# A four-layer graph network on one core: type factors in the first loop, id scans a stage earlier, two heads on ScalarE, weights loaded a stage earlier

## The chip, the cores and the metric

The kernel runs on one core of a Trainium2 chip. The metric is the device time of one execution in microseconds (us); lower is better. Engines are named TensorE (PE in the trace, PEld its weight loads), VectorE (DVE), ScalarE (ACT), GpSimd (POOL) and SyncE (SP). A name ending in q is an engine's sequencer, which issues DMAs.

## The reference

10,000 nodes with 512 features, 5,000 edges sorted by destination, four residual graph layers. Each layer normalizes its input and applies relu first:

```
h = relu(layernorm(x)); x = x + L0(h)   # edge MLP 640->1280->1280, mean by destination, node MLP
h = relu(layernorm(x)); x = x + L1(h)   # attention, 8 heads of 64, then layernorm
h = relu(layernorm(x)); x = x + L2(h)   # normalized graph convolution, relu
h = relu(layernorm(x)); x = x + L3(h)   # 512->128->512, sums by destination
```

What the change touches is in L1 and in the loading of weights for L2 and L3:

```
e = leaky_relu(e_src + e_dst) * (1 + et_emb[edge_type]) * edge_weight   # per edge and head
e_max = zeros.at[dst].max(e);  e = exp(e - e_max[dst])
alpha = e / (e_sum[dst] + 1e-10);  out = zeros.at[dst].add(h_src * alpha)
```

## The kernel before

Edges lie in 40 tiles of 128 (127 new ones per tile, one repeated), four tiles to a group, ten groups. Nodes lie in 80 tiles, 20 groups. Each product in float32 is made of three matmuls on a high and a low part (`three`): ScalarE casts the high part, VectorE subtracts it from the raw value to get the low part. The program is a row of stages, each a function with its own semaphores, with a barrier of all engines between two stages. Within a stage every engine runs its own list of instructions in the order written; semaphores alone tie the lists together.

**prepare** folds two weight matrices (W2 times the lower part of W3) into W23, ten row blocks: TensorE makes a block (`fold_part`), ScalarE casts it to `W23h` (L284), VectorE subtracts to `W23l` (L395). Beside it VectorE builds, for a group of edges per block, one-hot matrices (`a_onehot`, L378) and their products with slot numbers (`a_rowed`, L382), which TensorE sums into a histogram behind the block (`places`, L475 and L476). VectorE's order in a block is: low part of the next W2 block (`split`), one-hots, `a_rowed`, then the wait for ScalarE's `W23h`, `W23l`, one row statistic of the first gathered rows (L400, which waits for all eight gathers), and a conversion of ids (`spread`). Eight blocks are a loop of four rounds with an even and an odd block (`b` 0 and 1); two more blocks follow, written out. Around the ninth block VectorE computes the edge factor `fac` = (1 + et_emb[type]) * weight for the later attention: for each of eight types a comparison `pick`, a product `term` with the type's row of the table, and a sum (L430 to L433), four types ahead of the block and four behind it.

**layer1_messages** makes each edge's message (x W, 8 heads of 64) and its attention logits, group by group. **layer1_sums** is the attention stage. Its head turns the logits so that 80 partitions (group, head) hold 512 edges each and takes the maximum over edges with one destination by scans (`tensor_tensor_scan`): it loads the edges' destination ids, compares neighbours (`same`), scans `same` forward and backward (`left`, `right`: does the run reach the row's edge), scans the logits both ways (`top`), carries over between rows, subtracts, lets ScalarE take the exponential and turns back. `head_matrix` (L1587, 1600 columns) marks edges that belong to a tile's first destination. Then 40 tiles follow: GpSimd multiplies a tile's message by its eight weights (`e_Y`, L1674), ScalarE casts it (`e_Yh`, L1663), VectorE makes the low part (`e_Yl`, L1725), TensorE sums by destination (`e_s`, L1796 to L1800; `e_c` for the tile's first destination, L1803 to L1807), and VectorE adds 1e-10 to the sum of weights (`e_den`, L1728), takes the reciprocal (L1730) and scales (`e_T`, L1732), which SP stores. `e_Y` has four buffers, the sums two. Ahead of the loop, SP also loads the first rows of the next stage.

**layer1_nodes** (the second node stage) gathers each node's sum (GpSimd, L1897), adds it to the node's features on TensorE (L2035, L2037), normalizes and writes x2; VectorE has most of its work. **layer2_edges** (the second edge stage) gathers x2 rows by source, 40 tiles (GpSimd, L2099; each waits for the fourth before it), masks the repeated row of a group (L2135, `mask`, which waits for the group's four gathers), sums by destination and stores T2. On the side, at its fifth tile ScalarE issues the loads of L2's and L3's weights (`load_weights`, L2071 to L2075, 1.8 MB), which are cast and split at tiles 16 to 20; from the sixteenth tile on it loads rows for the next stage.

Of the kernel before, what the change touches and what calls it, by code (L numbers as in the profile page):

```python
# [13 lines left out]
P = 128  # L14
# [128 lines left out]
def prepare(nc, core, a, keep, l0):  # L143
# [10 lines left out]
    onehot_ready, hist_read, hist_done = sem("a_onehot"), sem("a_hist_read"), sem("a_hist")  # L154
    count_ready, root_ready = sem("a_count"), sem("a_root")
# [7 lines left out]
    with ExitStack() as st:  # L163
# [52 lines left out]
        with nc.Block() as block:  # L216
# [105 lines left out]
            def _(dve):  # L322
# [48 lines left out]
                def body(it, b, more, stat=False, tail=False):  # L371
# [21 lines left out]
                    for h in range(2):  # L393
# [3 lines left out]
                                          ALU.subtract).then_inc(fold_lo, 1)  # L397
                    if stat:
                        dve.wait_ge(x_loaded, 16 * 2 * GROUP)
                        dve.bn_stats(stt["raw"][:, bass.ds(g, 1), :].rearrange("p o c -> p (o c)"),  # L400
                                     X8[:, bass.ds(g, 1), :].rearrange("p o f -> p (o f)")).then_inc(ln_step, 1)
# [23 lines left out]
                def factors(types):  # L425

                    if 0 in types:
                        step(dve.memset(fac, 1.0))
                    for k in types:
                        step(dve.tensor_scalar(pick[:, :], typ_i[:, :], float(k), None, ALU.is_equal))  # L430
                        step(dve.tensor_tensor(term[:, :, :], over(pick[:, :].unsqueeze(2), [P, ET, HEADS]),
                                               over(emb[:, k * HEADS:(k + 1) * HEADS].unsqueeze(1), [P, ET, HEADS]), ALU.mult))
                        step(dve.tensor_tensor(fac, fac, term[:, :, :], ALU.add))  # L433
                    if HEADS - 1 in types:
                        step(dve.tensor_tensor(fac, fac, over(wgt[:, :].unsqueeze(2), [P, ET, HEADS]), ALU.mult))
# [885 lines left out]
def layer1_messages(nc, core, a, keep, x1, msg, logit, match):  # L1321
# [3 lines left out]
    built = sem("d_built")  # L1325
    idx_staged, go = sem("d_idx"), sem("d_go")
# [8 lines left out]
    with ExitStack() as st:  # L1335
# [26 lines left out]
        with nc.Block() as block:  # L1362
            @block.sync
            def _(sp):
                sp.dma_start(Wraw[:, :, :], a["W1T"].rearrange("(k p) n -> p k n", p=P)).then_inc(w_loaded, 16)
                for q, n in enumerate(("L1_gnn_a_src", "L1_gnn_a_dst")):
                    sp.dma_start(vec[:, q, :], a[n].rearrange("(o h) d -> o (h d)", o=1).broadcast_to([P, F])).then_inc(v_loaded, 16)

# [90 lines left out]
            def _(dve):  # L1459
# [43 lines left out]
                split_on_dve(dve, projv[:, 1, :, :], Ah[:, :, :], Al[:, :, :], w_hi, 3, w_lo)  # L1503
                def body(r, b, following):
# [86 lines left out]
def layer1_sums(nc, core, a, keep, msg, logit, match, x1, T1, ahead):  # L1591

    sem = core.sem
    ids_loaded, same_ready, linked = sem("s_ids"), sem("s_same"), sem("s_linked")
# [4 lines left out]
    den_step, scaled, go = (sem("e_" + n) for n in ("denstep", "scaled", "go"))  # L1599
    stored = [sem(f"e_st{b}") for b in range(GROUP)]  # L1600
    next_loaded = sem("e_next")
    LW = (GW, GW + HEADS)
    RS = 2
    CH = EG * HEADS
    CW = GROUP * P
    with ExitStack() as st:
        sb = lambda n, s, d=F32: core.sb(st, "e_" + n, s, d)
        L, top = sb("L", [CH, CW]), sb("top", [CH, CW])
        ids = sb("ids", [CH, CW], I32)
        same = sb("same", [CH, CW + 1], U16)  # L1610
        left, right = sb("left", [CH, CW]), sb("right", [CH, CW])
# [7 lines left out]
        zeros = sb("zeros", [P, GW + HEADS])  # L1619
        heads = sb("heads", [P, ET, ET], F32R)  # L1620
        den, inv = sb("den", [P, HEADS]), sb("inv", [P, HEADS])
# [1314 lines left out]
```

## Time and profile before

| | before |
|---|---|
| runs | 2678.44, 2680.8, 2684.7 us; median 2680.8 |
| profiled execution | 2684.97 us, of it span 2683.2 us |
| busy share of the span | TensorE 88%, VectorE 57%, ScalarE 40%, GpSimd 29% |
| DMA | 323.27 MB, mean 120 GB/s |

The span runs from the first to the last instruction of the profiled execution. A row of a timeline gives start and duration in us, engine, source line, operation, output and input tiles with shapes, and in brackets the engine's idle time just before and who ended it. Times below are counted from the span's start.

### The profile page before, as it was taken

Reading aid. Unit: us, or ns where it says so; the run is one execution under the profiler, and the core shown is the slowest. Engines: PE = TensorE matmul, PEld = TensorE weight load, DVE = VectorE, ACT = ScalarE, POOL = GpSimd, SP = SyncE. Lnnn points to the kernel's source line nnn. Section 1 sums busy time; section 2 is a strip of 40 time slices with the busy share of each in tenths; the row PEclk is TensorE's granted clock in tenths of the full one; section 3 lists DMA queues with packets and bytes.
Section 4 is the critical chain, followed back from the end, with each engine's and each line's share of the span. In section 5 each row is a group of like instructions: output and inputs, shape, how many; then the busy total and the mean of one; then the engine's idle time right before and its main releaser. Section 6 shows DMA issues by size and latency. Waiting matters only on the chain. (4 is left out here: it accounts for less than half of the span.)

```text
span 2683.2 us, 39090 instructions
## 1 busy us (share of the span) xinstructions
PE 2366.9 (88%) x13331; PEld 2026.0 (76%) x13331; DVE 1523.1 (57%) x3032; ACT 1065.8 (40%) x1929; POOL 779.1 (29%) x665
## 2 busy tenths in 40 slices
PE   7889999999999899999999959977777368999666
PEld 7878898998889789999999948866333256777555
DVE  6733333232323466666666644449799666778654
ACT  2234333343433433333333326643577353333342
POOL 1001010100100111111111134416688445665575
PEclk9989999999999899999999979989988688999888
DMA  6101010100101323333332233423377584776553
GB/s 220 49 9 60 20 59 20 41 22 15 59 20 59 111 86 127 124 114 120 109 108 103 68 118 103 117 105 118 124 280 262 176 294 156 261 263 235 187 173 124
DMA packets 119715, 323.27 MB, mean 120 GB/s; under 512 B 26268, under 2 KB 39708, under 8 KB 102346
## 3 DMA queue, kind: packets, MB, share of 16 engines
q1 hardware_dynamic: 74962, 221.10, 22.7%
q0 software_dynamic: 41696, 95.08, 11.7%
q10 hardware_dynamic: 2976, 6.07, 0.8%
q8 instruction: 43, 0.70, 0.1%
q14 instruction: 38, 0.31, 0.0%
HBM read 240.62 MB, written 128.49 MB: 138 GB/s over the span
## 5 line engine op out<-in xcount | busy, mean ns | idle before, releaser
L137 PE MATMUL b_y_ps<-W23h,b_Rh 128*128 128x320 f32 x800 | 249.2, 311 | 0.0
L138 PE MATMUL b_y_ps<-W23l,b_Rh 128*128 128x320 f32 x800 | 246.0, 308 | 0.0
L139 PE MATMUL b_y_ps<-W23h,b_Rl 128*128 128x320 f32 x800 | 246.0, 308 | 0.0
L1064 POOL DMA_INDIRECT c_G<-T,c_idx x80 | 83.5, 1044 | 451.4 <-DVE c_U L1168 429.0
L137 PE MATMUL b_hid_ps<-b_hTh,W1h 128*128 128x512 f32 x500 | 201.1, 402 | 7.9 <-ACT b_Rh L668 7.9
L137 PE MATMUL c_u_ps<-W1h,c_hTh 128*128 128x320 f32 x640 | 201.2, 314 | 1.4 <-DVE c_U L1168 1.4
L139 PE MATMUL b_hid_ps<-b_hTh,W1l 128*128 128x512 f32 x500 | 199.9, 400 | 0.0
L138 PE MATMUL b_hid_ps<-b_hTl,W1h 128*128 128x512 f32 x500 | 199.8, 400 | 0.0
L766 DVE TENSOR_TENSOR b_Rl<-b_R,b_Rh 128x512 fp32r<-128x512 f32 x100 | 69.2, 692 | 226.8 <-ACT b_Rh L668 226.8
L138 PE MATMUL c_u_ps<-W1l,c_hTh 128*128 128x320 f32 x640 | 197.7, 309 | 0.0
L139 PE MATMUL c_u_ps<-W1h,c_hTl 128*128 128x320 f32 x640 | 197.7, 309 | 0.0
L608 POOL DMA_INDIRECT b_X<-in_x,b_idx x32 | 32.2, 1008 | 490.8 <-PE b_tp_ps L869 482.3
L137 PE MATMUL c_o_ps<-W1h,c_zh 128*128 128x512 f32 x400 | 162.9, 407 | 0.0
L1101 ACT ACTIVATE c_R<-c_tp_ps,c_b 128x512 f32<-128x512 f32 x100 | 69.0, 690 | 231.5 <-PE c_tp_ps L1255 231.5
L138 PE MATMUL c_o_ps<-W1l,c_zh 128*128 128x512 f32 x400 | 158.0, 395 | 0.0
L139 PE MATMUL c_o_ps<-W1h,c_zl 128*128 128x512 f32 x400 | 157.8, 395 | 0.0
L791 DVE TENSOR_TENSOR b_Yl<-b_y_ps,b_Yh 128x320 fp32r<-128x320 f32 x80 | 39.3, 491 | 202.8 <-ACT b_Yh L680 202.8
L138 PEld LDWEIGHTS b_y_ps<-W23l,b_Rh 128*128 128x128 f32 x800 | 150.1, 188 | 0.5
L137 PEld LDWEIGHTS b_y_ps<-W23h,b_Rh 128*128 128x128 f32 x800 | 150.0, 188 | 0.4
L139 PEld LDWEIGHTS b_y_ps<-W23h,b_Rl 128*128 128x128 f32 x800 | 149.9, 187 | 0.0
L667 ACT ACTIVATE b_R<-b_hid_ps,b 128x512 f32<-128x512 f32 x100 | 68.9, 689 | 184.0 <-PE b_hid_ps L139 173.5
L680 ACT CAST b_Yh<-b_y_ps 128x320 fp32r<-128x320 f32 x80 | 34.1, 427 | 249.4 <-PE b_y_ps L139 249.4
(423 smaller groups left out, 6869.5 us busy)
## 6 DMA issues: line engine op xcount, KB each, us to landing
n_X<-x SPq DMA_DIRECT2D x20, 1028.0 KB, 7.2
x<-c_XB SPq DMA_DIRECT2D x19, 1028.0 KB, 3.9
b_X<-in_x SPq DMA_DIRECT2D x19, 1024.0 KB, 5.2
c_XB<-in_x SPq DMA_DIRECT2D x19, 1024.0 KB, 5.4
x<-g_O SPq DMA_DIRECT2D x19, 1024.0 KB, 3.8
out<-g_B SPq DMA_DIRECT2D x19, 1024.0 KB, 4.8
x<-n_O SPq DMA_DIRECT2D x18, 1032.0 KB, 10.0
g_X<-x SPq DMA_DIRECT2D x16, 1032.0 KB, 6.8
```

The costliest lines, as they stand in the source:

```text
L137: pe.matmul(out, ah, bh, start=first, stop=False)
L138: pe.matmul(out, ah, bl, start=False, stop=False)
L139: return pe.matmul(out, al, bh, start=False, stop=last)
L608: pool.indirect_dma_start(X[:, i // GROUP, i % GROUP, :], None, a["x"][:, :], bass.IndirectOffsetOnAxis(idx[:, i:i + 1], 0), bounds_check= ...
L667: act.activation(R[:, :], hid[:, m % 2, :], ACT.Relu, bias=l0["b1"][:, m:m + 1]).then_inc(relu_ready, 1)
L680: act.copy(Yh[:, t % 2, h * HALF:(h + 1) * HALF], y[:, h, 0:HALF]).then_inc(y_hi, 1)
L766: dve.tensor_tensor(Rl[:, m, :], R[:, :], Rh[:, m, :].bitcast(F32), ALU.subtract).then_inc(hid_lo, 1)
L791: dve.tensor_tensor(Yl[:, t % 2, w], y[:, h, 0:HALF], Yh[:, t % 2, w].bitcast(F32), ALU.subtract).then_inc(y_out[h], 1)
L1064: pool.indirect_dma_start(G[:, i // GROUP, i % GROUP, :], None, T0[:, :], bass.IndirectOffsetOnAxis(idx[:, i:i + 1], 0), bounds_check=ROWS ...
L1101: act.activation(R[:, k % 2, :], tp[:, k % 2, :], ACT.Relu, bias=b3[:, c:c + 1]).then_inc(z_hi, 1)
```

## The change

Five things, in the order of the program:

- prepare: `factors` is replaced by `factor(it, b)`, one type per block of the loop, with the comparison against a column of `iota_f` (the block's number) instead of a constant. The setting of `fac` to 1 stands ahead of the loop, the product with the weight behind the ninth block. The row statistics move: none in an even block, two in an odd one.
- layer1_messages: the ids are loaded there by SP once two match blocks are built, into parts of the `rows` buffer that are no longer needed; VectorE compares and scans forward in the ninth group and backward in the tenth. In layer1_sums these go, and `head_matrix` moves behind the subtraction of the maximum.
- layer1_sums, loop: GpSimd multiplies six heads (384 columns), ScalarE two, one instruction of 64 columns each. 1e-10 is added by one more matmul per tile (a matrix of ones times a constant), and VectorE's add goes; `inv` gets two buffers.
- layer1_nodes: SP issues the weights' five loads at the stage's start.
- layer2_edges: cast, split and bias product of the weights stand at its head; the first group's mask is split into tile 0, tile 1 and the other two.

The core of the diff:

```diff
@@ prepare, VectorE
-                    if stat:
-                        dve.wait_ge(x_loaded, 16 * 2 * GROUP)
-                        dve.bn_stats(... g ...).then_inc(ln_step, 1)
+                    if stat and b == 1:
+                        dve.wait_ge(x_loaded, 16 * 2 * GROUP)
+                        for i in (0, 1):
+                            dve.bn_stats(... it * 2 + i ...).then_inc(ln_step, 1)
+                    if stat:
+                        factor(it, b)
...
+                def factor(it, b):
+                    g, done = it * 2 + b, it * 6 + 3 * b
+                    dve.wait_ge(small_loaded, 64)
+                    dve.tensor_tensor(pick[:, :], typ_i[:, :], over(iota_f[:, bass.ds(g, 1)], [P, ET]), ALU.is_equal).then_inc(fac_step, 1)
+                    dve.wait_ge(fac_step, done + 1)
+                    dve.tensor_tensor(term[:, :, :], over(pick[:, :].unsqueeze(2), [P, ET, HEADS]),
+                                      over(emb[:, bass.ds(g * HEADS, HEADS)].unsqueeze(1), [P, ET, HEADS]), ALU.mult).then_inc(fac_step, 1)
+                    dve.wait_ge(fac_step, done + 2)
+                    dve.tensor_tensor(fac, fac, term[:, :, :], ALU.add).then_inc(fac_step, 1)
+                    dve.wait_ge(fac_step, done + 3)
+                step(dve.memset(fac, 1.0))
...
-                dve.wait_ge(small_loaded, 64)
-                factors(range(HEADS // 2))
                 body(KH // 2 - 1, 0, True)
-                factors(range(HEADS // 2, HEADS))
+                step(dve.tensor_tensor(fac, fac, over(wgt[:, :].unsqueeze(2), [P, ET, HEADS]), ALU.mult))
@@ layer1_messages
+                sp.wait_ge(built, 2)
+                sp.dma_start(runs["ids"], ...).then_inc(ids_loaded, 16)
...
                     message(g, 2)
+                    if isinstance(r, int):
+                        compare_back() if b else compare()
@@ layer1_sums, ScalarE, GpSimd, VectorE, TensorE
+                        act.wait_ge(y_lo, t + 1)
+                        for h in range(PH, HEADS):
+                            act.activation(Y[:, j, 0, h * HD:(h + 1) * HD], msg[...],
+                                           ACT.Identity, scale=logit[:, j, h, bass.ds(g, 1)]).then_inc(headed, 1)
+                        act.wait_ge(headed, (t + 1) * (HEADS - PH))
                         act.wait_ge(weighed, t + 1)
...
-                        pool.tensor_tensor(Y[:, j, :, :]..., over(logit[:, j, :, bass.ds(g, 1)], [P, HEADS, HD]),
+                        pool.tensor_tensor(Y[:, j, :, 0:PH * HD]..., over(logit[:, j, 0:PH, bass.ds(g, 1)], [P, PH, HD]),
...
                 dve.tensor_tensor(L[:, :], L[:, :], top[:, :], ALU.subtract).then_inc(shifted, 1)
+                head_matrix(dve, keep, heads).then_inc(init, 1)
...
-                    dve.tensor_scalar(den[0:rows, :], acc[0:rows, 1, GW:GW + HEADS], 1e-10, None, ALU.add).then_inc(den_step, 1)
-                    dve.wait_ge(den_step, n * 2 + 1)
-                    dve.reciprocal(inv[0:rows, :], den[0:rows, :]).then_inc(den_step, 1)
+                    dve.reciprocal(inv[0:rows, :], acc[0:rows, 1, GW:GW + HEADS]).then_inc(den_step, 1)
...
-                        pe.matmul(share, own, Ph[:, j, :, g], start=True, stop=False)
+                        pe.matmul(share, one[:, :], small[:, :], start=True, stop=False)
+                        pe.matmul(share, own, Ph[:, j, :, g], start=False, stop=False)
@@ layer1_nodes, SP, at its start
+                sp.dma_start(Wraw, a["W2nT"].rearrange("(k p) n -> p k n", p=P)).then_inc(w_loaded, 16)
+                sp.dma_start(Wf, a["WfT"]).then_inc(w_loaded, 16)
+                ... bg, bf (broadcast), bias (broadcast)
@@ layer2_edges
-                    if t == GROUP:
-                        load_weights(act)
-                    if t == 4 * GROUP:
-                        split_on_act(act, Wraw, ahead["Wh"][:, :, :], w_loaded, 16 * 5, w_hi)
+                act.copy(ahead["Wh"][:, :, :], Wraw).then_inc(w_hi, 1)      # ahead of the first rows
...
+                dve.tensor_copy(bgw, over(bg, [P, P])).then_inc(wide, 1)
+                split_on_dve(dve, Wraw, ahead["Wh"][:, :, :], ahead["Wl"][:, :, :], w_hi, 1, w_lo)
+                mask_tile(0)
+                mask_tile(1)
+                split(0)
                 mask(0)
-                split(0)
                 split(1)
```

## Rows read from the trace of the kernel before

**Rows 1.** The page, busy time (share) and instructions of each engine.

```profile
PE 2366.9 (88%) x13331; PEld 2026.0 (76%) x13331; DVE 1523.1 (57%) x3032; ACT 1065.8 (40%) x1929; POOL 779.1 (29%) x665
```

**Rows 2.** Timeline of TensorE, its three long stalls in prepare.

```profile
46.52 0.21 PE L475 MATMUL a_hist_ps<-a_onehot 128*128 128x80 bf16 x1 [3.99 <-DVE a_rowed L382]
...
119.83 0.25 PE L475 MATMUL a_hist_ps<-a_onehot 128*128 128x80 bf16 x1 [5.11 <-DVE a_rowed L382]
...
131.73 0.25 PE L475 MATMUL a_hist_ps<-a_onehot 128*128 128x80 bf16 x1 [5.07 <-DVE a_rowed L382]
```

**Rows 3.** Timeline of ScalarE in prepare: second, third and eighth block's cast.

```profile
42.65 0.75 ACT L284 CAST W23h<-a_fold_ps 128x320 f32 x2 [7.58 <-PE a_fold_ps L139]
...
57.89 0.76 ACT L284 CAST W23h<-a_fold_ps 128x320 f32 x2 [13.33 <-PE a_fold_ps L139]
...
105.35 0.76 ACT L284 CAST W23h<-a_fold_ps 128x320 f32 x2 [7.57 <-PE a_fold_ps L139]
```

**Rows 4.** Timeline of VectorE in prepare.

```profile
40.15 0.69 DVE L400 BATCH_NORM_STATS2 ax_raw<-b_X  x1 [5.52 <-DMA b_X<-in_x,src]
...
105.94 0.89 DVE L395 TENSOR_TENSOR W23l<-a_fold_ps,W23h 128x320 f32 x2 [2.44 <-ACT W23h L284]
...
109.09 0.33 DVE L428 MEMSET fac<- 128x320 f32 x1
...
114.54 1.49 DVE L338 TENSOR_TENSOR a_W2l<-a_W2m,a_W2h 128x1280 fp32r<-128x1280 f32 x1
```

**Rows 5.** Timeline of VectorE at the end of the message stage.

```profile
1772.17 1.29 DVE L1466 TENSOR_TENSOR d_hTl<-d_tp_ps,d_hTh 128x512 fp32r<-128x512 f32 x2 [3.46 <-ACT d_hTh L1416]
...
1792.68 0.43 DVE L1471 COPY msg<-d_m_ps 128x260 f32<-128x260 f32 x1 [4.63 <-PE d_m_ps L139]
```

**Rows 6.** Timelines of ScalarE and VectorE, head of the attention stage.

```profile
1794.75 1.28 ACT L1651 ACT_TABLE_LOAD   x1 [1.69 <-PEq L104]
1796.15 0.56 ACT L1653 COPY e_L<-e_turn_ps 80x512 f32<-80x512 f32 x1
...
1795.13 1.76 DVE L1587 TENSOR_TENSOR e_heads<-heads,dstk 128x1600 fp32r<-128x1600 int32 x1
...
1798.46 0.69 DVE L1688 TENSOR_TENSOR e_same<-e_ids 80x511 uint16<-80x511 int32 x1 [1.56 <-DMA e_ids<-in_dst_flat]
...
1801.44 1.19 DVE L1694 TENSOR_TENSOR_SCAN e_top<-e_same,e_L 80x512 f32<-80x512 uint16 x1
...
1811.08 0.49 DVE L1717 COPY logit<-e_back_ps 128x320 f32<-128x320 f32 x1 [1.55 <-PE e_back_ps L1777]
```

**Rows 7.** Timelines of GpSimd, VectorE and ScalarE in the attention loop.

```profile
1842.42 1.06 POOL L1674 TENSOR_TENSOR e_Y<-msg,logit 128x512 f32 x1 [0.83 <-DVE e_Yl L1725]
1844.32 1.06 POOL L1674 TENSOR_TENSOR e_Y<-msg,logit 128x512 f32 x1 [0.83 <-DVE e_Yl L1725]
...
1843.09 0.94 DVE L1725 TENSOR_TENSOR e_Yl<-e_Y,e_Yh 128x512 fp32r<-128x512 f32 x1
1843.95 0.15 DVE L1728 TENSOR_SCALAR e_den<-e_s_ps 128x8 f32<-128x8 f32 x1
1844.14 0.20 DVE L1730 RECIPROCAL e_inv<-e_den 128x8 f32<-128x8 f32 x1
...
1887.91 0.68 DVE L1725 TENSOR_TENSOR e_Yl<-e_Y,e_Yh 128x512 fp32r<-128x512 f32 x1
...
1842.90 0.62 ACT L1663 CAST e_Yh<-e_Y 128x512 fp32r<-128x512 f32 x1 [1.26 <-PE e_c_ps L1807]
```

**Rows 8.** Timelines of ScalarE and TensorE, start of the second node stage.

```profile
1896.11 1.28 ACT L1921 ACTIVATE n_D<-ident,has 128x128 f32<-128x128 f32 x4 [11.06 <-PEq L104]
...
1903.72 2.07 PE L2035 MATMUL n_z_ps<-n_G,n_D 128*128 128x512 f32 x2 [11.57 <-DMA n_G<-T,slot]
```

**Rows 9.** Second edge stage: GpSimd's timeline; engines' busy time, TensorE clock, DMA share, GB/s.

```profile
2139.12 1.00 POOL L2099 DMA_INDIRECT f_X<-x,src  x1 [3.35 <-DMA f_X<-x,src]
...
2135.00:2145.00 10.00, 5.64 (x33) 4.60 (x34) 5.97 (x11) 6.39 (x11) 5.03 (x5) 0.87 1.02 348
```

More of the change, by code:

```diff
@@ L423, in _ @@
                 fac = keep["fac"][:, :, :]
[L425 to L435, printed above, removed]
+                def factor(it, b):
[9 more added lines that the diff above has]
+                step(dve.memset(fac, 1.0))
                 with dve.Fori(0, KH // 2 - 1) as it:
@@ L1503, in _, with compare, compare_back @@
                 split_on_dve(dve, projv[:, 1, :, :], Ah[:, :, :], Al[:, :, :], w_hi, 3, w_lo)
+                def compare():
+                    CW, same, ids = GROUP * P, runs["same"], runs["ids"]
+                    dve.memset(same[:, 0:1], 1).then_inc(same_ready, 1)
+                    dve.memset(same[:, CW:CW + 1], 1).then_inc(same_ready, 1)
+                    dve.wait_ge(ids_loaded, 16)
+                    dve.tensor_tensor(same[:, 1:CW], ids[:, 1:CW], ids[:, 0:CW - 1], ALU.is_equal).then_inc(same_ready, 1)
+                    dve.wait_ge(same_ready, 3)
+                    on = same[:, 0:CW]
+                    dve.tensor_tensor_scan(runs["left"], on, on, 1.0, ALU.mult, ALU.mult).then_inc(same_ready, 1)
+                def compare_back():
+                    CW = GROUP * P
+                    on_back = runs["same"][:, CW:0:-1]
+                    dve.tensor_tensor_scan(runs["right"][:, ::-1], on_back, on_back, 1.0, ALU.mult, ALU.mult).then_inc(same_ready, 1)
                 def body(r, b, following):
@@ L1608, in layer1_sums @@
         L, top = sb("L", [CH, CW]), sb("top", [CH, CW])
-        ids = sb("ids", [CH, CW], I32)
-        same = sb("same", [CH, CW + 1], U16)
-        left, right = sb("left", [CH, CW]), sb("right", [CH, CW])
+        same, left, right = runs["same"], runs["left"], runs["right"]
         rows = sb("rows", [1, 4 * CH])
@@ L1782, in _ @@
                 pe.sem_inc(scaled, RS)
-                pe.wait_ge(init, 4)
+                pe.wait_ge(init, 3)
                 for h in range(2):
                     pe.matmul(c[0:ET, h, 0:LW[h]], zeros[:, 0:ET], zeros[:, 0:LW[h]], start=True, stop=False)
+                pe.wait_ge(small_step, 5)
+                pe.matmul(c[0:ET, 1, GW:GW + HEADS], one[:, 0:ET], small[:, :], start=False, stop=False)
                 pe.wait_ge(p_lo, 1)
+                pe.wait_ge(init, 4)
                 for g in range(EG):
@@ L2854, in program @@
                     logit = core.sb(w, "logit", [P, GROUP, HEADS, EG])
-                    core.run(layer1_messages, a, keep, x1, msg, logit, match)
+                    rows = keep["rows"][0:EG * HEADS, :]
+                    CW = GROUP * P
+                    runs = {"ids": rows[:, 0:2 * CW].bitcast(I32), "same": rows[:, 2 * CW:3 * CW + 1],
+                            "left": rows[:, 4 * CW:6 * CW].bitcast(F32), "right": rows[:, 6 * CW:8 * CW].bitcast(F32)}
+                    core.run(layer1_messages, a, keep, x1, msg, logit, match, runs)
                     ahead = {"X": core.sb(after, "n_X", [P, 4, GROUP, XV], side="right"),
@@ L2859, in program @@
                              "beta": core.sb(after, "n_beta", [P, F], side="right")}
-                    core.run(layer1_sums, a, keep, msg, logit, match, x1, T1, ahead)
+                    core.run(layer1_sums, a, keep, msg, logit, match, x1, T1, ahead, runs)
             if stop_after >= 4:
-                core.run(layer1_nodes, a, keep, x1, T1, x2, ahead)
+                G, bias = core.sb(m, "g_G", [P, 2, GROUP, F + 2]), core.sb(m, "g_bias", [P, F])
+                spare = G[:, :, :, :].rearrange("p b j f -> p (b j f)")
+                weights, wide = KF * F, (KF + 2) * F
+                vectors = (spare[:, 0:weights].rearrange("p (k n) -> p k n", n=F), spare[:, weights:weights + F],
+                           spare[:, weights + F:wide], spare[:, wide:wide + P], spare[:, wide + P:wide + P + 1])
+                core.run(layer1_nodes, a, keep, x1, T1, x2, ahead, vectors, bias)
             after.close()
```

107 lines of the change are left out of this document (52 added, 55 removed).

## The prediction

> **What bounds the kernel now.** I read the page's busy table first: TensorE is busy for 88% of the span [rows 1], so over most of the kernel a saving on another engine buys nothing. The change touches four places where that may not hold, so I read each by its own timeline. In the first stage (prepare) TensorE has three long stalls, 3.99, 5.11 and 5.07 us, all on VectorE's `a_rowed` [rows 2]: there VectorE sets the time. In the attention stage (layer1_sums) the head is a chain of VectorE scans [rows 6], and in its tile loop VectorE's instructions follow each other without idle time while GpSimd waits for them [rows 7]. The second edge stage (layer2_edges) waits for gathers with all DMA engines busy [rows 9]. Barriers separate the stages, so what one gains the next does not give back, and I add the stages up.
>
> **Type factors inside the first loop.** The loop first: from W23h at 57.89 to W23h at 105.35 five blocks take 9.49 us each, but the step from 42.65 to 57.89 takes 15.24, so 5.75 us are lost once [rows 3]. The cause is VectorE's first row statistic, which waits 5.52 us until the gathered rows land at 40.15 [rows 4]; `a_rowed` of the next block is behind it in program order, hence the stall at 46.52 [rows 2]. After the change the even block has no statistic, and the odd block takes two, behind the W23h at 42.65, when the rows are there. In its place the even block waits for four small loads, of which the trace shows no landing; they are issued ahead of the loop's own weights on the same queue, so I take them as landed (rival b). Gain 5.75.
>
> Added per block is one type: pick, product, sum. Memset and four types take 109.09 to 114.54 = 5.45, without the memset (0.33) 5.12, one type 1.28 [rows 4]. VectorE idles 2.44 per block until W23h [rows 4], but TensorE needs `a_rowed` at its block's end, about when W23h is cast (105.35), 0.59 before VectorE starts (105.94) [rows 3, 4]; cover 1.85. Even blocks shift by 1.28-0.69 (the statistic's time), odd ones by 1.28+0.69 = 1.97 [rows 4]. So three odd blocks overrun by 0.12: +0.35. Bounds: 0, and 1.5 if the computed addresses cost 0.4 a block more. The memset goes ahead of the loop, into the wait that ended at 40.15.
>
> Behind the loop TensorE's second and third stall are both on VectorE [rows 2], which works from 105.94 on. Removed from this chain: memset and four types (5.45), then the other four (the same instructions, 5.12). Added: the last loop block's 1.97. Net 8.6. TensorE was waiting 5.11 and 5.07 at these points [rows 2], so the second stall shrinks to 5.11-5.45+1.97 = 1.6 and the third to about zero; VectorE stays the one waited for. The tail behind is VectorE work that does not change. Stage: -5.75+0.35-8.6 = -14.0 us; bounds -8 (the small loads late, the stall stays) and -16 (TensorE, stalling less, is through with the tail's matmuls sooner).
>
> **Id scans.** In the message stage VectorE gets, in group 8, a compare and one scan: 0.69, and by the stretch from 1798.46 to 1801.44 that holds the compare and both scans, 1.15 per scan [rows 6]; 1.9 with two small memsets, where it idles 3.46. In group 9 it gets one scan, where it idles 4.63 [rows 5]. Cost nothing; without that cover 3.1. The ids' load goes on SP, whose queue is empty by then.
>
> The attention stage's head loses these, its wait for the ids (1.56) and the heads matrix. The first scan that stays starts at 1801.44; its input is copied by ScalarE from 1796.15 for 0.56, so it can start at 1796.75 [rows 6]: -4.69. The new constants (two memsets, two copies, one subtract) take the time of the heads matrix, 1.76 from 1795.13, and no more [rows 6]. The heads matrix comes back ahead of the probabilities' copy, where VectorE idles 1.55 [rows 6]: 1.76-1.55, with its start +0.25. Net -4.45; bounds -4.7 and -3.
>
> **The attention loop.** Period 1.90 (GpSimd at 1842.42 and 1844.32). VectorE: low part 0.94 (from 1843.09), add of 1e-10 at 1843.95, reciprocal at 1844.14, so the add holds 0.19 of the chain; without GpSimd beside it the low part takes 0.68 [rows 7]. GpSimd's 1.06 for 512 columns becomes 0.80 for 384, in proportion. It starts 0.3 behind the low part's end (1844.03 to 1844.32) and overlaps the next low part by 0.39 (1843.09 to 1843.48), which stretches it by 0.26. With 0.26 less of GpSimd and 0.19 less of VectorE in between, 0.32 of overlap remain, a stretch of 0.21. Period 1.90-0.19-0.05 = 1.66.
>
> The Trainium skill (SBUF — State Buffer, Who interferes with whom) says that a VectorE instruction with two SBUF inputs and a reading GpSimd instruction lock each other out whole. By it the period is GpSimd's wait, its run and the low part's rest, 0.3+0.80+0.54 = 1.64, and removing the add alone would be worth nothing.
>
> I take 0.25 a tile. Some 31 tiles run at the steady period: -7.75. Five at the end have no GpSimd beside them and lose only the add: -0.95. The start, where buffers fill, two tiles' worth: -0.5. Loop -9.2. TensorE gets one matmul of 8 columns per tile, hidden as it waits for VectorE. ScalarE gets two scaled copies of 64 columns; four of 128 columns take 1.28 [rows 8], so at most 0.32 each, with the cast (0.62, 1.26 idle before it [rows 7]) 1.26 to 1.4 of 1.66. Bounds of the loop: -1 (ScalarE's added instructions make it the pace) and -12.
>
> **Weights loaded by the second node stage.** Five loads, 1.8 MB, go on SP's queue at that stage's start; SP's next load there waits for the first group anyway. They meet GpSimd's gathers, whose landing starts TensorE at 1903.72 after 11.57 idle [rows 8]. In the edge stage the same 1.8 MB beside gathers stopped GpSimd for 3.35 [rows 9], with stores running too; here there are none. Bounds 0 and 3.8; I take +1.5, nearer to 0 as most of the load is over when the group's last gather is issued. I let it stand as a delay of the stage.
>
> The Trainium skill (DMA: Bandwidth & Descriptors, Queues, rings and completion order) says that a DMA engine takes turns between its queues by packets. By that a gather waits for a packet or two and not for the load: some 0.5 instead of 1.5.
>
> In the edge stage those bytes go. All DMA engines are busy (share 1.02) at 348 GB/s, and 1.8 MB / 348 GB/s = 5.2 us; the direct trace is the stop of 3.35 [rows 9]. I take -5.2; bounds -3.3 and -7. The weights' cast and subtract move to the stage's head, where ScalarE and VectorE wait for the first rows. Masking the first two tiles alone starts them earlier, but the second group's mask stands before the first output, so that gains nothing.
>
> **Sum.** -14.0-4.45-9.2+1.5-5.2 = -31.35 us. The profiled execution took 2684.97 (span 2683.2 and 1.8 around it), so 2653.6; the median of the runs shown is 2680.8, 4.2 less, so 2649.
>
> **Rivals.** (a) The attention loop keeps its period: GpSimd's time does not fall with its columns, or ScalarE becomes the pace at 1.9. For: ScalarE's instructions per tile go from one to three, with two more waits. Against: 1.4 of 1.66 us. Lost 9.2: 2658. (b) The first loop keeps its stall, the small loads being late, or the added type is not covered: lost 5.75, 2655. For: the cover of the odd blocks is overspent by 0.12. Against: a loss of that size needs 2 us more in each of three odd blocks. (c) More than summed: the first stage at -16 (-2), no delay in the node stage (-1.5), the edge stage at -7 (-1.8): 2644. (d) Slower: ScalarE loads a function table at each change between scaled copy and cast in the attention loop, two of 1.28 [rows 6] per tile; 2.56+1.3 = 3.9 us a tile, 40x(3.9-1.9) = +80 in place of -9.2, so 2649+9+80 = 2738. It decides from two loads per tile; one gives 2.6 a tile and 2686. Against: the node stage does four scaled copies in 1.28 without a load between [rows 8]. (e) Nothing comes of it, each part lying beside other work: 2681; against it stand the three stalls.
>
> **Chances.** Forecast 0.55, (a) 0.15, (b) 0.12, (c) 0.13, (d) 0.03, (e) 0.02. The likeliest gives 2649. The range takes in (a), (b), (c) and some scatter of the runs: 2640 to 2662. A measurement can tell about 0.2% (5.4 us) from no change; faster 0.95, same 0.02, slower 0.03.
>
> **What would show it.** First stage: W23h in steps of 9.5 throughout, stalls behind the loop of 1.6 and about 0. Attention head: the first scan 2.0 us behind ScalarE's table load (1794.75) and not 6.7. Loop: GpSimd 0.80, low part near 0.9, period 1.66, no table load. Node stage: TensorE's first matmul 9.1 us behind ScalarE's first instruction and not 7.6. Edge stage: no stop of 3.35 at GpSimd's fifteenth gather, and 5 us less in all. The forecast is wrong if a period stays, or if VectorE idles where I have it as the chain.

## The result, and the profile after

The changed kernel takes 2667.2 us (median of 5 runs, 2663.5 to 2673.7) against 2680.8 before: a ratio of 0.9947 with a 95% interval of 0.9936 to 0.9958. It is faster, as forecast, but by 13.6 us; 31.8 had been predicted, and 2667.2 lies above the range of 2640 to 2662. The profiled execution after took 2665.81 us (span 2664.1), 19.2 less than the one before, which lies 4.2 above its median while the one after lies 1.4 below. By these two the parts can be compared.

| Stretch, in the two profiled executions | before | after | difference | forecast |
|---|---|---|---|---|
| prepare: start of the next stage | 147.6 | 134.7 | -12.9 | -14.0 |
| message stage and what precedes it | | | -0.2 | 0 |
| attention head: table load to first low part | 19.5 | 14.9 | -4.6 | -4.45 |
| attention loop: first low part to last `e_T` | 79.07 | 69.87 | -9.2 | -9.2 |
| second node stage: ScalarE's first `n_D` to the end of the last 512-column `n_O` | 212.8 | 222.9 | **+10.2** | +1.5 |
| second edge stage: first `f_c` to last `f_T` | 92.8 | 92.9 | **+0.1** | -5.2 |
| the last two stages | | | -2.6 | 0 |

The busy line of the page after, TensorE's stalls on `a_rowed` in prepare, and ScalarE and VectorE at the attention head:

```profile
PE 2373.3 (89%) x13372; PEld 2029.8 (76%) x13372; DVE 1521.9 (57%) x2998; ACT 1084.7 (41%) x2009; POOL 774.6 (29%) x665
...
52.70 0.21 PE L478 MATMUL a_hist_ps<-a_onehot 128*128 128x80 bf16 x1 [0.62 <-DVE a_rowed L383]
...
113.75 0.21 PE L478 MATMUL a_hist_ps<-a_onehot 128*128 128x80 bf16 x1 [2.46 <-DVE a_rowed L383]
120.55 0.21 PE L478 MATMUL a_hist_ps<-a_onehot 128*128 128x80 bf16 x1 [2.43 <-DVE a_rowed L383]
...
1781.62 1.28 ACT L1674 ACT_TABLE_LOAD   x1 [1.69 <-PEq L104]
1783.75 1.22 DVE L1722 TENSOR_TENSOR_SCAN e_top<-rows,e_L 80x512 f32<-80x512 uint16 x1
```

Of the stalls of 3.99, 5.11 and 5.07 us [rows 2] the first is gone and the other two are halved; three blocks of the loop now wait 0.6 each (the first line and two like it, of 0.57 and 0.56). The scan starts 2.1 us behind the table load and no longer 6.7 [rows 6].

The node stage: first n_D and n_z (ScalarE, TensorE), then VectorE's sum n_O beside GpSimd's add of beta, at the stage's start and near its end:

```profile
1869.19 0.98 ACT L1958 ACTIVATE n_D<-ident,has 128x128 f32<-128x128 f32 x3 [10.03 <-PEq L104]
1879.38 1.22 PE L2072 MATMUL n_z_ps<-n_G,n_D 128*128 128x512 f32 x1 [13.96 <-DMA n_G<-T,slot]
...
1894.00 0.75 DVE L2026 SCALAR_TENSOR_TENSOR n_O<-n_W,nz_rstd,n_X 128x512 f32<-128x512 f32 x1
1894.67 5.03 DVE L2026 SCALAR_TENSOR_TENSOR n_O<-n_W,nz_rstd,n_X 128x512 f32<-128x512 f32 x1
1894.97 4.18 POOL L1943 TENSOR_TENSOR n_X<-n_X,n_beta 128x2048 f32<-128x2048 f32 x1
...
2068.37 4.23 POOL L1943 TENSOR_TENSOR n_X<-n_X,n_beta 128x2048 f32<-128x2048 f32 x1 [9.97 <-ACT n_H L1965]
2068.50 4.65 DVE L2026 SCALAR_TENSOR_TENSOR n_O<-n_W,nz_rstd,n_X 128x512 f32<-128x512 f32 x1
```

TensorE starts 10.19 us behind ScalarE and not 7.61 [rows 8]. And an n_O that takes 0.75 us takes 5.03 when GpSimd's add runs beside it; it ends 0.5 us after the add. Four are so (5.03, 3.50, 4.65, 4.65), which loses 17.83-4x0.75 = 14.8 us. Before there was one long n_O, beside the last two of three adds in a row (GpSimd, then VectorE):

```profile
2074.91 12.40 POOL L1906 TENSOR_TENSOR n_X<-n_X,n_beta 128x2048 f32<-128x2048 f32 x3
2079.28 8.60 DVE L1989 SCALAR_TENSOR_TENSOR n_O<-n_W,nz_rstd,n_X 128x512 f32<-128x512 f32 x1 [0.20 <-POOL n_X L1906]
```

That lost 7.9 us. Start and sums together: 2.6+6.9 = 9.5 of the 10.2.

### The profile page after: what moved, and what is told of

It reads as the page before. It is cut to its first block and busy times, and to the rows that moved or that the text cites. A ratio compares the mean times of both kernels' runs of the same rounds, so it can differ in the third digit from the quotient of the medians.

```text
span 2664.1 us, 39349 instructions
## 1 busy us (share of the span) xinstructions
PE 2373.3 (89%) x13372; PEld 2029.8 (76%) x13372; DVE 1521.9 (57%) x2998; ACT 1084.7 (41%) x2009; POOL 774.6 (29%) x665
## 5 line engine op out<-in xcount | busy, mean ns | idle before, releaser
L2072 PE MATMUL n_z_ps<-n_G,n_D 128*128 128x512 f32 x160 | 93.0, 665 | 52.3 <-ACT n_D L1958 38.1
```

Source lines behind the costliest of these rows:

```text
L2072: pe.matmul(z[:, i, :], D[:, g % 2, j, :], G[g % RG][:, j, :], start=True, stop=False)
```

## The experiments

The kernel before, run beside them, had medians of 2680.8 to 2681.1 us; stage times come from the profile of each run.

### Where the weights are loaded

**e1_weights_back**: part 5 undone.

```diff
@@ layer1_nodes, SP
-                sp.dma_start(Wraw, ...)  # and the four others
@@ layer2_edges: as in the kernel before
+                    if t == GROUP:
+                        load_weights(act)
```

> The changed kernel with its last part undone: the five weight loads, their cast and their use stand again in the second edge stage, everything else is as changed. Theory A: the loads beside the first gathers delay the node stage's start, and the delay puts GpSimd's adds of beta onto VectorE's sums n_O; in the edge stage the loads used time that was free. Then TensorE's first n_z stands 7.6 us behind ScalarE's first instruction again (10.2 with the loads), the stage from there to the last n_O is 208 us and not 215, the edge stage stays at 93 us, and the kernel takes 2657. Theory B: the long n_O are chance, and the loads cost their 5.2 us of transfer in the edge stage as forecast. Then the node stage stays near 215 and the edge stage is 98: 2670.

Measured: 2662.2 us (2652.9 to 2671.8). The first n_z is 7.63 us behind ScalarE, one long n_O (8.70) is left, the node stage takes 212.1. The edge stage takes 93.6. The median is 5 above theory A's 2657, with runs 19 us apart.

**e2_weights_late**: the same loads behind the node stage's last load of rows.

```diff
@@ layer1_nodes, SP
-                sp.dma_start(Wraw, ...)  # and the four others, at the head
                         load(g + RX)
+                    if g + RX == NG - 1:
+                        sp.dma_start(Wraw, ...)  # and the four others
```

> The changed kernel with the five weight loads issued by SyncE behind its last load of rows in the node stage (group 15's turn) and not at the stage's head. Theory A (start delayed, adds pushed onto n_O): the first n_z is 7.6 us behind ScalarE's first instruction, the two long n_O at the start (5.03 and 3.50 us) are gone, and 7 to 10 us come back: 2657 to 2660. Theory B (the long n_O are chance, and the 1.8 MB cost the same wherever they are moved): 2667, with long n_O somewhere.

Measured: 2660.5 us (2651.3 to 2663.8), first n_z 7.65 behind ScalarE, one long n_O (8.69), node stage 212.3, edge stage 93.1. Theory A holds in both by the stage times: away from the head the loads cost the node stage nothing, at its head they cost 10 us, most of it through the sums. Theory B's edge stage of 98 did not come.

### GpSimd's add beside VectorE's sum

**e3_add_waits**:

```diff
@@ layer1_nodes, GpSimd
                     pool.wait_ge(h_ready, GROUP * g + GROUP)
+                    if g:
+                        pool.wait_ge(row_summed, GROUP * g)
                     pool.sem_inc(go, 1)
```

> The changed kernel with one wait more in the node stage: GpSimd's add of beta for group g starts only when VectorE has summed group g-1, so that it runs beside VectorE's statistics and weighing, which read PSUM. Theory A (an n_O, whose inputs lie in SBUF, and GpSimd's add hold each other off): no n_O above 1 us, of the 14.8 us that the four long ones lose most comes back, the stage from the first n_z to the last n_O takes 201 to 204 us and not 215.4: 2653 to 2656. Rival: the long n_O have another cause, such as the gathers being issued; then they stay, 2667. A second rival: GpSimd, with its gathers and add at 9.6 us a group, is the pace, and the wait makes it later: slower than 2667.

Measured: 2648.1 us (2646.0 to 2654.6), ratio 0.9882 [0.9859, 0.9904]: 19 us less than the change for one wait. VectorE's and GpSimd's timelines at the same place as above:

```profile
1895.47 0.75 DVE L2028 SCALAR_TENSOR_TENSOR n_O<-n_W,nz_rstd,n_X 128x512 f32<-128x512 f32 x1
1896.44 4.18 POOL L1945 TENSOR_TENSOR n_X<-n_X,n_beta 128x2048 f32<-128x2048 f32 x1
1896.45 2.49 DVE L2004 BATCH_NORM_STATS2 nz_raw<-n_z_ps 128x6 f32<-128x512 f32 x4
1899.39 2.73 DVE L2014 SCALAR_TENSOR_TENSOR n_W<-n_z_ps,nz_mv,n_gamma 128x512 f32<-128x512 f32 x4
```

The add starts when the four sums are through and runs beside the statistics and the weighing, which read PSUM and keep their 2.49 and 2.73 us. No n_O is above 0.8, and the stage takes 204.3 us, 8.5 less than before the change. It still starts late (9.46 behind ScalarE): with the adds off the sums, the late start costs nothing. Theory A holds and both rivals fall, though the gain is larger than its 2653 to 2656: beside the four long ones, eight n_O of the change had taken 1.01 to 1.03 us.

### What bounds the second edge stage

**e4_gathers8**:

```diff
@@ layer2_edges
-    x_loaded = [sem(f"f_x{j}") for j in range(GROUP)]
+    NX = 2 * GROUP
+    x_loaded = [sem(f"f_x{j}") for j in range(NX)]
...
-                    if t >= GROUP:
-                        pool.wait_ge(x_loaded[t % GROUP], 16 * (t // GROUP))
+                    if t >= NX:
+                        pool.wait_ge(x_loaded[t % NX], 16 * (t // NX))
```

> The changed kernel with eight semaphores in place of four for the row gathers of the second edge stage, so that eight and not four are under way at a time. Theory C (four gathers under way are the limit, about 2.14 us a tile, and so bytes taken out of the stage buy nothing): the stage of 93 us gets shorter by 5 to 13 us, 2654 to 2662. Theory D (the DMA engines are full at some 325 GB/s and set the pace): 93 us as before, 2667; the 1.8 MB that left the stage then need another explanation.

Measured: 2663.8 us (2660.1 to 2667.2); the stage takes 90.1 us. Neither theory came: 2.8 us is less than C's 5 to 13, and D's full engines do not fit the rates below. GpSimd no longer waits for rows, but VectorE's `f_T` waits 17.0 us for stores. In the four profiles with eight gathers (e4, e9, e13, e14) this wait is 17.0 to 18.4 us, in the nine with four and without the loads 5.3 to 15.1: part of what theory C promised moves to the stores. Three stretches of ten us, aligned at 10, 20 and 30 us behind the stage's first matmul, of the kernel before, of the change, and one late stretch of e4 (busy time of each engine, TensorE clock, DMA share, GB/s):

```profile
2127.30:2137.30 10.00, 8.00 (x44) 6.83 (x45) 6.52 (x11) 7.48 (x12) 6.73 (x6) 0.75 0.84 263
2137.30:2147.30 10.00, 6.17 (x37) 5.06 (x36) 5.29 (x9) 5.01 (x8) 4.85 (x5) 0.83 1.03 356
2147.30:2157.30 10.00, 6.34 (x44) 4.77 (x41) 7.92 (x14) 7.78 (x12) 6.29 (x7) 1.00 1.01 313
```

```profile
2110.70:2120.70 10.00, 6.41 (x28) 5.66 (x29) 5.85 (x10) 6.55 (x11) 7.76 (x8) 0.50 0.72 195
2120.70:2130.70 10.00, 7.08 (x41) 6.46 (x40) 6.49 (x13) 5.60 (x9) 5.66 (x6) 0.74 0.85 261
2130.70:2140.70 10.00, 6.62 (x45) 5.38 (x44) 6.98 (x12) 7.20 (x13) 5.12 (x5) 0.94 1.02 288
```

```profile
2155.40:2165.40 10.00, 6.23 (x29) 4.62 (x28) 5.36 (x8) 2.15 (x4) 7.76 (x6) 0.67 1.02 406
```

Before, these thirty us carried 68, 95 and 25 GB/s more: the weights' 1.8 MB (188 GB/s x 10 us = 1.9 MB). Without them the rate falls and the stage is no shorter. They were issued from 2130.63 on and the last landed 12.6 us after its issue at 2132.86, beside the gathers, of which GpSimd still issued one each 1.30 to 1.58 us until 2135.8. Its first stop came with them, 3.35 us at the fifteenth [rows 9], and comes without them at the sixteenth:

```profile
2124.69 1.50 POOL L2126 DMA_INDIRECT f_X<-x,src  x1 [2.60 <-DMA f_X<-x,src]
```

And a share of 1.02 is no full load: at the same share e4 moves 406 GB/s, the change 288.

### The attention loop

**e5_only_by_pe** and **e6_only_by_act**: each of the loop's two edits alone.

```diff
@@ e5, layer1_sums: GpSimd takes all heads
-    PH = HEADS - 2
+    PH = HEADS
...
-                            act.activation(Y[:, j, 0, h * HD:(h + 1) * HD], ...)
@@ e6, layer1_sums: 1e-10 by VectorE
-                    dve.reciprocal(inv[0:rows, :], acc[0:rows, 1, GW:GW + HEADS]).then_inc(den_step, 1)
+                    dve.tensor_scalar(den[0:rows, :], acc[0:rows, 1, GW:GW + HEADS], 1e-10, None, ALU.add).then_inc(den_step, 1)
+                    dve.wait_ge(den_step, n * 2 + 1)
+                    dve.reciprocal(inv[0:rows, :], den[0:rows, :]).then_inc(den_step, 1)
...
-                        pe.matmul(share, one[:, :], small[:, :], start=True, stop=False)
```

> The changed kernel with the attention loop's second edit undone: GpSimd weighs all eight heads again (512 columns) and ScalarE none; 1e-10 still comes from TensorE. Read is the step from one low part to the next where TensorE's granted clock is 1.0. Theory of the forecast (the add of 1e-10 holds 0.19 us of a chain in which GpSimd and VectorE only stretch each other in part): 1.71. Rival, the lock (VectorE's low part and GpSimd's weighing, both reading SBUF, hold each other out whole, so that what VectorE does in between is hidden): 1.88 to 1.90, the edit alone is worth nothing.

> The changed kernel with the attention loop's first edit undone: VectorE adds 1e-10 again, TensorE has no matmul for it; GpSimd still weighs six heads and ScalarE two. Same step, same clock. Theory of the forecast (partial stretch): 1.85, GpSimd's shorter run is worth 0.05 alone. Rival, the lock: GpSimd's wait, its run of 0.8 and the rest of the low part make the round, so 1.64 to 1.67 as with both edits.

Measured: e5 2675.3 us (2659.1 to 2686.1), step 1.89; e6 2662.8 us (2658.5 to 2667.5), step 1.67. GpSimd and VectorE in the loop at TensorE's full clock, first e5, then e6, then the change:

```profile
1840.90 1.06 POOL L1698 TENSOR_TENSOR e_Y<-msg,logit 128x512 f32 x1 [0.83 <-DVE e_Yl L1748]
1841.38 1.13 DVE L1748 TENSOR_TENSOR e_Yl<-e_Y,e_Yh 128x512 fp32r<-128x512 f32 x1
1842.80 1.06 POOL L1698 TENSOR_TENSOR e_Y<-msg,logit 128x512 f32 x1 [0.83 <-DVE e_Yl L1748]
```

```profile
1840.75 0.84 POOL L1703 TENSOR_TENSOR e_Y<-msg,logit 128x384 f32 x1 [0.83 <-DVE e_Yl L1753]
1841.42 0.72 DVE L1753 TENSOR_TENSOR e_Yl<-e_Y,e_Yh 128x512 fp32r<-128x512 f32 x1
1842.41 0.84 POOL L1703 TENSOR_TENSOR e_Y<-msg,logit 128x384 f32 x1 [0.82 <-DVE e_Yl L1753]
```

```profile
1841.22 0.84 POOL L1703 TENSOR_TENSOR e_Y<-msg,logit 128x384 f32 x1 [0.83 <-DVE e_Yl L1753]
1841.69 0.91 DVE L1753 TENSOR_TENSOR e_Yl<-e_Y,e_Yh 128x512 fp32r<-128x512 f32 x1
1842.89 0.84 POOL L1703 TENSOR_TENSOR e_Y<-msg,logit 128x384 f32 x1 [0.83 <-DVE e_Yl L1753]
```

In all three the round is GpSimd's 0.83 of waiting and its own run: 0.83+1.06 = 1.89, 0.83+0.84 = 1.67. What VectorE has in between does not count. Take the add away and the low part begins earlier and lasts as much longer (0.72 becomes 0.91): it ends 0.5 to 0.6 us behind GpSimd in each. At the start of the change's loop, where the low part begins first, it is GpSimd that is stretched, to 1.28 from 0.84. The Trainium skill (SBUF — State Buffer, Who interferes with whom) says that the two hold each other out for whole instructions; both runs agree with it, and the forecast's partial stretch (1.71 and 1.85) falls. In whole loops, low clock and last tiles included, e5 takes 77.4 us and e6 70.8, against 79.1 before and 69.9 after.

**e10_before_again** and **e11_after_again**: both kernels unchanged, because the loops of the runs so far differed.

> The kernel before, unchanged, for a second profile: how many tiles of the attention loop run at the half clock. Theory F (the moment at which the granted clock rises varies from run to run in every one of these kernels; before, a tile at the half clock costs 2.3 to 2.5 us against 1.89, after the change 2.48 against 1.67): another number than the 3 of the first profile, and a loop longer by 0.4 to 0.6 a tile. Rival: before the change the clock always rises after 3 tiles, and only the changed loop has late rises.

> The changed kernel, unchanged, for a second profile and more times. Theory F: between 4 and 25 tiles at 2.48 us, not the 4 of the first profile, and the loop from the first low part to the last output longer than its 69.9 us by 0.81 for each further one; median 2664 to 2668 with runs 10 to 20 us apart. Rival: the loop takes 70 us again and the scatter of the runs comes from another stage.

Measured (a step is from one low part to the next): e10 2678.6 us in one run, loop 79.07 us as in the first profile, the same first steps in both (1.26, 1.47, 2.29, 2.48, 2.49, then 1.87 to 1.89). e11 2668.2 us (2662.3 to 2685.1), loop 86.62 us, 22 steps above 2.2 where the first profile has one. Stretches of the loop's start in the first profile of the change, then the first and last of e11's at the low clock and one at the high clock:

```profile
1801.00:1805.00 4.00, 4.00 (x24) 3.76 (x23) 3.64 (x6) 1.84 (x6) 3.18 (x4) 0.50 0.34 131
1805.00:1809.00 4.00, 4.00 (x40) 3.97 (x39) 3.68 (x8) 3.22 (x9) 1.74 (x3) 1.00 0.34 131
```

```profile
1803.00:1811.00 8.00, 8.00 (x44) 7.64 (x43) 6.17 (x10) 4.16 (x12) 4.54 (x6) 0.50 0.26 100
...
1843.00:1851.00 8.00, 8.00 (x45) 7.64 (x44) 4.49 (x9) 3.72 (x11) 3.04 (x4) 0.50 0.31 118
1851.00:1859.00 8.00, 8.00 (x48) 7.62 (x49) 5.07 (x11) 3.32 (x9) 2.85 (x4) 0.56 0.30 113
...
1867.00:1875.00 8.00, 7.06 (x65) 6.73 (x62) 7.86 (x15) 5.23 (x15) 4.10 (x5) 1.00 0.40 155
```

At a granted clock of 0.50, which is 1.2 GHz, TensorE is busy without a gap and does a tile in 2.48 us: it is the pace, and VectorE and GpSimd are idle for part of each tile. At 1.00 the round of 1.67 is back. Each tile at the low clock thus costs 0.81 us, and the number of them varies: in nine profiles with the changed loop it takes 69.9, 69.9, 69.9, 72.0, 73.2, 75.3, 81.0, 83.4 and 86.6 us. For the changed kernel's loop theory F holds; for the one before its rival does (always three, only the changed loop is late), as far as two profiles go. The times fit: the 23 runs of before beside e5 to e8 lie within 7.7 us, the eleven of the change (its own and e11) within 22.8, and the longest of each set, 2673.7 and 2685.1, has the lowest mean granted clock of its set, 0.938 and 0.932 (the others 0.941 to 0.947).

**e8_busy_head**:

```diff
@@ layer1_sums, TensorE, at four waits of the head
+                def busy(n):
+                    for i in range(n):
+                        pe.matmul(s[:, i % (2 * RS), 0:GW], zeros[:, 0:P], zeros[:, 0:GW], start=True, stop=True)
+                busy(3)
                 pe.wait_ge(local, 2)
```

> The changed kernel with eight matmuls more in the attention stage's head, of zeros into a PSUM tile that is not in use yet, placed where TensorE waits for VectorE and ScalarE. Theory E (the loop starts at the half clock, at which TensorE needs 2.48 us a tile against 1.67, for 6 to 19 tiles from run to run, and this is most of the scatter of the runs): if they bring the clock up ahead of the loop, the loop takes 66 to 67 us from its first low part to its last output, not 70 to 81, the median falls by 4 to 10 us to 2657 to 2663 and the scatter with it. Rival: the granted clock stays at 0.5 into the loop all the same, 2667 and the same scatter, or 1 us more if the added matmuls stand in the way of the scans.

Measured: 2667.3 us (2658.5 to 2685.6), loop 72.0. TensorE is busy for 6.74 of the 8 us from 1789 to 1797, just ahead of its first tile, but the granted clock is 0.50 there and in the 8 us that follow. The rival holds: this did not bring the clock up.

**e12_act_again** (e6 once more), **e13_all_pe** and **e14_all_again**: the last two are all edits together (below), with and without TensorE's added matmul.

> The changed kernel with 1e-10 added by VectorE again, as before in this study, for a second profile and more times. Theory G (the 8-column matmul, which makes a tile at the half clock 2.48 us of TensorE, keeps the loop at that clock for long): no step above 2.2 us, loop near 70.8 us again, median 2661 to 2664. Rival, chance: a stretch of 5 or more tiles above 2.2 us in this profile or runs 15 us apart.

> The kernel with all the edits of this study together, but with 1e-10 by TensorE as in the change (the matmul and its constants are there). Theory G: the loop is longer than 70.5 us in the profile or in most runs, each tile at the half clock costing 0.8: median 4 to 10 us above the kernel without the matmul, runs 10 us apart or more. Rival, chance: the same median within 2 us.

> The kernel with all the edits together and 1e-10 added by VectorE, for a second profile and more times on the same chip as the one with the matmul. Theory G: loop near 70.5 us, no step above 2.2 us, median 2642 to 2646. Rival, chance: a long stretch at the half clock here too.

Measured: e12 2663.3 us (2655.3 to 2668.6), loop 70.8. e13 2645.6 us (2637.7 to 2656.4), loop 69.9 in its profile. e14 2641.5 us (2637.6 to 2644.8), loop 70.5. All four profiles of the changed loop without the matmul (e6, e9, e12, e14) have loops of 70.5 to 70.8 and no step above 2.2. The steps alone do not show the clock, as without the matmul one at the low clock is 2.05: the matmul makes a tile there 2.48 us of TensorE, where before TensorE's first two tiles were 2.26 apart. The granted clock shows it: it rises 4.5 to 7.5 us behind the first low part in all six profiles without the matmul (these and the two of before), and 8.5 to 59.2 us behind it in all ten with it (the nine and e5). In the runs, medians with the matmul are higher by 4.5 us (change against e6), 4.8 (e11 against e12) and 4.1 (e13 against e14, runs 19 us apart against 7); the intervals of each pair overlap, so the size is uncertain. Why the clock rises late with it, no row shows; this stays open.

### The first loop, and all together

**e7_stats_lag**:

```diff
@@ prepare, VectorE
-                    if stat and b == 1:
-                        for i in (0, 1):
-                            dve.bn_stats(... it * 2 + i ...)
+                    if stat and not (isinstance(g, int) and g == 0):
+                        row_stats(g - 1)
```

> The changed kernel with the row statistics of the first loop one per block again, each one block late (block g takes group g-1's, the last behind the loop; the first round of the loop is written out). Theory A (the odd block overruns because it has two statistics beside the added type): all steps of W23h are 9.5, the three steps of 10.2 are gone, the next stage starts 2 to 3 us earlier. Rival (the added type with its computed addresses overruns in every block once the statistics are even): steps of 9.8 to 9.9 throughout, nothing gained.

ScalarE's casts of W23h from the second to the fourth block, the change first, then e7:

```profile
42.70 0.76 ACT L285 CAST W23h<-a_fold_ps 128x320 f32 x2 [7.57 <-PE a_fold_ps L139]
52.20 0.75 ACT L285 CAST W23h<-a_fold_ps 128x320 f32 x2 [7.59 <-PE a_fold_ps L139]
62.48 0.76 ACT L285 CAST W23h<-a_fold_ps 128x320 f32 x2 [8.37 <-PE a_fold_ps L139]
```

```profile
42.74 0.76 ACT L285 CAST W23h<-a_fold_ps 128x320 f32 x2 [7.57 <-PE a_fold_ps L139]
52.24 0.75 ACT L285 CAST W23h<-a_fold_ps 128x320 f32 x2 [7.59 <-PE a_fold_ps L139]
61.73 0.75 ACT L285 CAST W23h<-a_fold_ps 128x320 f32 x2 [7.57 <-PE a_fold_ps L139]
```

In the change VectorE runs the two statistics and the added type like this, behind the second block's low part, and then goes on to the next block:

```profile
44.09 1.28 DVE L402 BATCH_NORM_STATS2 ax_raw<-b_X  x2
45.28 0.18 DVE L433 TENSOR_TENSOR a_pick<-a_typ,a_iotaf 128x40 f32<-128x40 int32 x1
...
46.76 0.43 DVE L334 CAST rows<-a_rows 128x512 int32 x1
47.31 1.49 DVE L339 TENSOR_TENSOR a_W2l<-a_W2m,a_W2h 128x1280 fp32r<-128x1280 f32 x1
```

From the statistics at 44.09 to the next low part at 47.31 are 3.22 us; before, with one statistic and no type, 0.92 (68.77 to 69.69). So 2.30 are added, not the 1.97 of the forecast. In e7 the step of 10.28 becomes 9.49 (9.59 in the odd blocks that follow), and the next stage starts at 132.9 and not 134.7: theory A, with -1.9 just under its 2 to 3. The time of the whole, 2669.0 us (2666.1 to 2676.0), does not show it; the attention loop of the profiled run has 18 steps above 2.2.

**e9_all**: e2, e3, e4, e7 and e6's add by VectorE in one kernel, without the constants for the matmul.

> The changed kernel with what the runs so far point to, together: GpSimd's add of beta waits for VectorE's sums of the group before, the weights are loaded late in the node stage, the row statistics are one a block and one block late, eight gathers are under way in the second edge stage, and 1e-10 is added by VectorE again (no matmul and no constants for it). If the gains add up, beginning from 2648 with the waits alone: start of the node stage -2.5, first loop -2, edge stage -1.7, and TensorE's 0.2 us less for each tile at the half clock -1 to -4: 2638 to 2641. Rival: the weights' delay costs nothing once the adds keep off the sums, and the rest is inside the scatter: 2648.

Measured: 2644.4 us (2641.8 to 2650.9), and 2641.5 as e14, ratio 0.9856 [0.9841, 0.9870]. Forecast and rival (2648) both miss; the time lies between them. It beats both kernels, the change by 23 to 26 us. Against e3's 2648.1 that is 4 to 7 us of the forecast 7 to 10; node stage 204.3 to 204.9, as with the wait alone. So the late loads add nothing once the adds keep off the sums, and this part of the rival holds.

## Why the prediction missed

**What held.** The loop's stall went, the head lost 4.6 us of a forecast 4.45, and the scans cost nothing in the message stage (prepare's 12.9 stand as 13.1 at the attention stage's start).

**"I take +1.5 ... I let it stand as a delay of the stage."** This step failed most: 10.2 us. The delay itself is 2.6, inside the bounds. What was missing is what the delay moves: VectorE's sum waits out a GpSimd add that it meets, and the kernel before had its adds, except the last two, almost wholly beside work on PSUM. A late TensorE makes VectorE late, but not GpSimd, whose first adds wait for ScalarE: its first add stands 11.07 us behind ScalarE's first instruction before and after, its second 26.03 and 25.78. e2 and e3 show it from both sides. From the packet turns of the Trainium skill (DMA: Bandwidth & Descriptors, Queues, rings and completion order) I had drawn a wait of a packet or two, 0.5; with 2.6 measured, that reading does not hold here. No row shows the turns themselves.

**"All DMA engines are busy (share 1.02) at 348 GB/s, and 1.8 MB / 348 GB/s = 5.2 us."** This failed too. Three profiles with the loads in the edge stage give 92.6, 92.8 and 93.6 us, nine without them and with four gathers under way 91.0 to 93.1, mean 91.8: the means differ by 1.2 us, and the two groups overlap. I took a share for a capacity, and a stop of 3.35 at one gather for a loss of the stage; that stop comes without the load too (2.60).

**The attention loop.** The 9.2 came out in the profiled run, but not for my reason: by e5 the add is worth nothing in the steady round, by e6 ScalarE's heads are worth all of that round and 8.3 of the 9.2. The sum is also luck: thirty steady steps gave 6.6 (0.22 each, not 0.25), the first seven steps 1.9 and not 0.5, the last tiles 0.7. "TensorE gets one matmul of 8 columns per tile, hidden as it waits for VectorE" failed at the low clock, where TensorE waits for nobody. The median of the nine loops is 73.2 us, 3.3 above the profiled one. As far as the runs tell, the edit that was to save VectorE 0.19 a tile costs time instead.

**The first loop.** "Three odd blocks overrun by 0.12" was 0.7 to 0.8 each, +2.2 and not +0.35. The added work was 2.30 and not 1.97, and the cover was 0.28 less than 1.85: I took `a_rowed` to be needed at the cast (105.35), but the first histogram matmul, ahead of which TensorE waits for it, stands at 105.07. 0.12+0.33+0.28 = 0.73.

Behind the loop, from the eighth block's cast to the next stage, the gain was 9.4 (105.35 to 147.6 before, 101.91 to 134.7 after) and not 8.6, while the two stalls came out at 2.46 and 2.43 and not at 1.6 and 0. VectorE is the chain here. Counted from that cast, the second stall ends 2.6 us earlier and the third 7.7, which is the forecast less a new wait of VectorE for ScalarE (0.75, before `a_W2l`). The second stall is longer than forecast by that wait. The third is longer because TensorE got faster: its work between the two took 6.83 us before and 4.37 after. Before, its granted clock was 0.50 behind each of the three stalls; after the change it is 1.00 until TensorE's last product of the stage. VectorE's wait for the last histogram shrinks by 0.8 with it, and another of 0.92 for ScalarE (before, at 137.58) is gone. These 1.7 us the prediction had only in its bound of -16, and without the clock. The same clock stands behind the first stall: of the 5.75 us lost there 3.99 are the stall, and the rest fits the time at 0.50 that follows it, from 46.8 to 50.0 (an estimate: half of 3.2 us is 1.6, the rest is 1.76). A stretch behind the second stall before and the stretch of both stalls after (TensorE's clock is the third number from the end), then VectorE's wait before and after:

```profile
118.50:125.00 6.50, 5.17 (x23) 4.83 (x24) 6.16 (x18) 3.01 (x5) 0.00 (x0) 0.50 0.00 0
...
111.30:127.00 15.70, 10.68 (x78) 9.89 (x78) 14.01 (x31) 11.51 (x16) 0.00 (x0) 1.00 0.00 0
...
133.62 0.24 DVE L387 TENSOR_SCALAR a_found<-a_hist_ps 128x80 f32<-128x80 f32 x1 [1.94 <-PE a_hist_ps L496]
...
121.62 0.24 DVE L388 TENSOR_SCALAR a_found<-a_hist_ps 128x80 f32<-128x80 f32 x1 [1.13 <-PE a_hist_ps L499]
```

Terms: 8.7 (node stage) + 4.0 (edge stage) + 1.1 (prepare) + 3.3 (low clock) = 17.1 of the 18.2 us by which the median missed; the last term is an estimate, as the loop of the unprofiled runs is not seen. The -2.6 of the last two stages is scatter: from the first `g_o` to the end they take 455.1 and 452.3 us in the two profiles of before, 451.4 to 453.5 in those of the change.

## What to carry to other kernels

When a load or a wait shifts one engine against another, look in the profile for pairs of instructions on VectorE and GpSimd that both read SBUF, and ask which other work each would meet after the shift; a wait that fixes which pairs meet can be worth more than the edit. Take a DMA gain only from an event at the end of the stage that moves with it, not from bytes over the rate of a busy stretch. An instruction added to an engine that "waits anyway" has to be priced at its slowest clock and in the stretch where it is the pace.

## What the runs showed of the hardware

- An n_O of two SBUF inputs took 5.03 us instead of 0.75 beside a GpSimd add of 4.18, and 8.60 to 8.70 beside the last two of three adds in a row; instructions on VectorE that read PSUM kept their times beside the same add (n_W, 0.74 us with and without it).
- TensorE, busy for 8.00 of every 8 us, stayed at a granted clock of 0.50 from 1803 to about 1858 us in e11, and in the first profile of the same kernel it rose 7.4 us behind the loop's first product.
- The granted clock was 0.50 behind TensorE's stalls of 3.99, 5.11 and 5.07 us in prepare, and stayed at 1.00 through the two of 2.46 and 2.43 us after the change.
- DMA engines at a share of 1.02 moved 288 GB/s in one stretch of the second edge stage and 406 in another.
